# One expert's gather moved ahead of a down-projection block in an eight-expert mixture, with its two copies on the side engines

### What does this kernel compute?

```python
# cap 93 rows for each of 8 experts, HID 2048
probs = softmax(xf @ gate_w.T + gate_b)
topw, topi = top_k(probs, 2)
wm = where(routed, w_te, -1.0)
sel_w, sel_idx = top_k(wm.T, cap)          # which rows each expert takes
xg = xf[sel_idx]                           # the gather ("dispatch" in the kernel)
h = gelu(einsum('ecd,edh->ech', xg, w1) + b1)
out = einsum('ech,ehd->ecd', h, w2) + b2
of = zeros((T, D)).at[sel_idx].add(out * sel_w)
```

### What does the change do?

On TensorE `dispatch(e + 1)` stands ahead of `down(e, 1)` instead of behind it. On ScalarE and VectorE the matching copies stand ahead of `weights(n + 8)` instead of behind it. No operation is added or removed, no buffer and no wait is changed; `free` is a record of who last used each bank, and follows the new order.

```diff
@@ ScalarE, a_moe @@
                 gelu(e, 3)
+                if e + 1 < NE:
+                    dispatch(e + 1)
                 weights(n + 8)
                 if e + 1 < NE:
-                    dispatch(e + 1)
                     gathered_T(e + 1)
@@ TensorE, pe_moe @@
                 gelu(e, 3)
-                down(e, 1)
                 if e + 1 < NE:
                     dispatch(e + 1)
+                down(e, 1)
                 down(e, 2)
                 if e + 1 < NE:
                     gathered_T(e + 1)
```

### Where does the old version spend its time?

The page is one execution under the profiler, slowest core; times in us unless marked ns, Lnnn a source line. Parts: engine busy times, 40 slices in busy tenths (PEclk is TensorE's granted clock), DMA queues, the critical chain, the costliest instruction groups (busy, mean ns, idle before and its releaser), DMA issues.

```text
span 2156.3 us, 36026 instructions
## 1 busy us (share of the span) xinstructions
PE 2096.2 (97%) x13312; PEld 1956.7 (91%) x13312; DVE 1491.4 (69%) x3168; ACT 1119.2 (52%) x2999; POOL 869.1 (40%) x699
## 2 busy tenths in 40 slices
PE   8887999989999999999999999999999999999998
PEld 7766666677789999999999999999999999999997
DVE  8737988665366667767766677677666776776676
ACT  4534667624355455555554555555545555555464
POOL 0000000201165445555554555555545555555461
PEclk9888999999989999999999999999999999999999
DMA  6000899950131111123211111122111112221110
GB/s 215 1 28 11 301 333 332 272 188 1 34 120 63 63 63 63 63 65 107 81 63 63 63 63 63 65 104 83 63 63 63 63 63 66 106 81 63 60 45 24
DMA packets 89161, 201.15 MB, mean 93 GB/s; under 512 B 8196, under 2 KB 12580, under 8 KB 88985
## 3 DMA queue, kind: packets, MB, share of 16 engines
q1 hardware_dynamic: 86746, 196.28, 26.6%
q0 software_dynamic: 2240, 2.57, 0.5%
HBM read 196.31 MB, written 2.51 MB: 92 GB/s over the span
## 4 chain that ended last, share of the span: by engine, by line
PE 91%; DVE 4%; ACT 2%; DMA 1%; POOL 1%; issue 1%; SPq 0%; DVEq 0%; POOLq 0%; ACTq 0%
PE PS L54 82%; PE PS L53 5%; PE PS L57 4%; DMA YH<-y_rows,IH 1%; DMA X<-in_x 0%; DVE SM L107 0%; DVE OHs L68 0%; POOL SM L60 0%; DVE X L60 0%; POOL YL L125 0%; DVE OHd L69 0%; POOL YH L125 0%; ACT EE L88 0%; DVE JU L66 0%; DVE M L75 0%
## 5 line engine op out<-in xcount | busy, mean ns | idle before, releaser
L54 PE MATMUL PS<-ZH,WS 128*128 128x314 f32 x4096 | 946.5, 311 | 0.0
L54 PEld LDWEIGHTS PS<-ZH,WS 128*128 128x128 f32 x4096 | 692.2, 189 | 0.0
L54 PE MATMUL PS<-ZL,WS 128*128 128x314 f32 x2048 | 626.1, 306 | 0.0
L60 DVE TENSOR_TENSOR ACC<-ACC,PS 128x314 f32<-128x314 f32 x1008 | 476.6, 477 | 196.8 <-PE PS L54 186.8
L54 PEld LDWEIGHTS PS<-ZL,WS 128*128 128x128 f32 x2048 | 387.7, 189 | 0.0
L60 POOL TENSOR_TENSOR WS<-RAW,WS 128x512 fp32r<-128x512 f32 x256 | 326.1, 1294 | 117.0 <-ACT WS L88 117.0
L60 POOL TENSOR_TENSOR ZS<-ZS,ZQ 128x628 f32<-128x628 f32 x128 | 198.3, 1549 | 231.0 <-ACT ZQ L88 231.0
L60 POOL TENSOR_TENSOR ML<-MF,MH 128x400 fp32r<-128x400 f32 x124 | 130.7, 1054 | 364.5 <-ACT MH L88 364.5
L88 ACT ACTIVATE ZH<-PS,g1T 128x628 fp32r<-128x628 f32 x128 | 100.4, 785 | 313.8 <-PE PS L54 313.8
L88 ACT ACTIVATE EE<-EE,SM 125x100 f32<-125x100 f32 x640 | 233.0, 376 | 0.1
L88 ACT ACTIVATE MF<-PS 128x400 f32<-128x400 f32 x128 | 64.7, 505 | 315.9 <-PE PS L53 315.9
(11 more groups left out here) (354 smaller groups left out, 3565.3 us busy)
## 6 DMA issues: line engine op xcount, KB each, us to landing
RAW<-in_L_ffn_wz_w SPq DMA_DIRECT2D x66, 1024.0 KB, 5.9
RAW<-in_L_ffn_w SPq DMA_DIRECT2D x64, 1024.0 KB, 6.5
RAW<-in_L_ffn_Wq_w SPq DMA_DIRECT2D x32, 1024.0 KB, 8.6
CB<-c_rows SPq DMA_DIRECT2D x32, 195.3 KB
RAW<-in_L_gnn_W SPq DMA_DIRECT2D x4, 1024.0 KB, 15.9
RAW<-in_L_ffn_Wkv_w SPq DMA_DIRECT2D x4, 1024.0 KB, 15.2
RAW<-in_L_ffn_Wk_T SPq DMA_DIRECT2D x2, 1024.0 KB, 17.6
WB<-w_rows SPq DMA_DIRECT2D x6, 273.4 KB
```

What stands on the lines that cost most here:

```text
L54: return self.q.matmul(o, l, r, start=start, stop=stop)
L60: return Nothing() if self.q is None else self.q.tensor_tensor(out=o, in0=a, in1=b, op=op)
```

### How fast was the old version?

| | before |
|---|---|
| median of 3 runs | 2159.52 us (2158.04 to 2159.65) |
| time of the profiled execution | 2158.04 us |
| its span | 2156.3 us |
| mean granted TensorE clock | 0.982 |
| busy PE / PEld | 2096.2 us (97%) / 1956.7 us (91%) |
| busy DVE / ACT / POOL | 1491.4 us (69%) / 1119.2 us (52%) / 869.1 us (40%) |
| chain that ended last | PE 91%, DVE 4%, ACT 2%, DMA 1%, POOL 1% |

### What was expected?

TensorE was taken to bound the mixture between experts and everything behind it, the last gather's chain the stage's end. Waits of 8.7 us less 2.76 us gave 5.9 us: 2159.5 + 5.9 = 2165.4 us, range 2160.8 to 2171.0.

### What happened to the run time?

The edit cost 0.63% of the run time.

The changed kernel takes 2174.24 us (median of 4 runs, 2172.09 to 2175.50) against 2159.59 us before (4 runs, 2158.04 to 2163.32). The ratio is 1.0063, with a 95% interval of 1.0051 to 1.0076: slower by some 13.6 us by the ratio (the two medians are 14.65 us apart), where 5.9 us were forecast and 2171.0 us was the upper bound. Taken with 17 more executions the changed kernel took between 2169.58 and 2177.58 us, four times 2171.05 us or less.

What follows compares the result with a forecast made beforehand.

Steps and rivals of the forecast that it cites:

- That nothing could be won between experts, and that the wait for bank 7 opens: Mixture stage: TensorE has no idle time between experts, so moving dispatch only opens waits for ScalarE's gelu of block 3.
- The case for "not slower": Bank 7 waits 0.8 us for seven experts, mostly regained at the last gather: about 2161.5 us; within 0.2% 0.28, faster 0.07.
- That the two side engines have room: ScalarE and VectorE: copies put ahead of weights(n + 8) delay only blocks used an expert later; no time added.
- The size of the waits, 8.7 us: TensorE ahead of moved dispatches: about 1.4 us for five experts (7.0 us), about 0.85 us for the last two (1.7 us).
- The sum: Mixture stage: 8.7 us of TensorE waits less 2.76 us at the last gather, 5.9 us later at the end.
- The last gather, 2.76 us handed back: Stage end: last dispatch stands ahead of a 2.76 us down block, so GpSimd's gather begins only 5.9 us later.
- That the stage's delay passes to the end: Behind the mixture everything is bound by TensorE, so the stage's 5.9 us reach the kernel's end.

### Why was the prediction right in its direction and wrong in its size?

**The main cause.** The moved dispatch's first matmuls write two columns of bank 7 of PSUM, the memory that takes TensorE's results, and ScalarE still reads that bank in the gelu of block 3. TensorE, which had no idle time in this stage before, now stands still ahead of each of the seven moved dispatches: 1.41 or 1.42 us five times, 0.79 and 0.77 us. With the two columns put into a free bank and all else of the change kept, the kernel took 2157.07 us against 2161.83 us before on that chip; with the change as it is it took 2174.60 us against 2161.89 us. That wait, with the clock behind it, is the whole loss. The two columns lie among the 376 that the gelu reads, so the wait is needed whether one guards the bank or the addresses; two other columns of bank 7 were not tried. The Trainium skill, "PSUM — Partial Sum Buffer", section "PSUM bank collisions raise a hardware error", has the rule "Semaphore-guard PSUM by **bank × quadrant** (by bank is the simple version), not by address". The kernel's waits follow it; no run here shows what happens without them.

**That nothing could be won between experts, and that the wait for bank 7 opens: right.** In expert 4 of the kernel before the gelu ended at 342.81 and TensorE's transposes at 341.54, and the 2.76 us block that used to stand between the transposes and the dispatch was moved behind it. The case for "not slower" took waits of 0.8 us for all seven experts; five are 1.4 us. (Its own terms add up to 2161.3 us, not 2161.5.)

**That the two side engines have room: right as far as the runs can tell.** With TensorE's old order and only the side engines' lists changed the kernel took 2162.22 us against 2161.83 us.

**The size of the waits, 8.7 us: some 1.3 us too small.** The idle time in the rows after, 8.6 us, is what was forecast, but the distance from one dispatch to the next grows by more than the idle time: by 1.62 us for a wait of 1.41 us, where the clock does not fall. With throw-away matmuls in the waits, which keep the clock out of it, five experts grow by 1.6 us each and the last two by 0.83 and 1.04 us, together 9.95 us. The missing 0.2 us was in the row that the wait was counted from. The transposes' row ends at 341.05 + 0.49 = 341.54, but in the kernel before the next matmul starts 0.22 us ahead of that end:

```profile
341.05 0.49 PE L57 MATMUL PS<-ident,HS 94*128 94x94 f32 x4
...
341.32 0.45 PE L54 MATMUL PS<-HW,GEH 128*94 128x512 f32 x1
```

In a full stream the rows overlap by so much, and a wait takes that overlap away as well.

**The clock: the step that failed.** The sum gave each wait its own length and let the matmuls behind it go at full speed. In the trace of the change the clock falls to its lower level, 1.2 GHz, behind three of the seven waits (mean 0.69 in such a stretch of 5.5 us and 0.50 from 267 to 269 us, against 1.00 from 241 to 440 us before), and is back well before the next one. The 35 matmuls from one dispatch to the next transposes then take 10.70 us in place of 9.16 us. Three times that is 4.6 us, a third of the loss. In the times, filling the waits with matmuls gave back 3.1 us (2174.60 to 2171.48 us, on one chip). The trace before already had a fall behind an idle time of 3.91 us, ahead of the last combine (granted clock 0.68 in the 6 us from 444), and what a wait of 1.4 us would do was left out of sum and rivals. The Trainium skill, "TensorE: Matmul & The Clock Gate", section "Part 1: The HAM clock gate", says that the throttled state is the default and activity releases it, and that the same kernel measures another number of slow matmuls from run to run. The traces agree with the second: three of seven waits are followed by a fall in one and four of seven in another, of other experts.

**The last gather, 2.76 us handed back: half of it.** It was forecast that the end of the stage hangs on GpSimd's gather alone, so that a dispatch standing a block of 2.76 us earlier would give back all of it. From the last dispatch to the last combine (the matmuls that add in the last expert's rows) TensorE takes 46.22 us in place of 44.89 us, 1.33 us more, so only 1.43 us came back. VectorE's list shows why. Before, its additions of the gathered rows waited for the transfer:

```profile
437.62 3.10 DVE L60 TENSOR_TENSOR X<-X,YL 125x512 f32<-125x512 f32 x5 [1.37 <-DMA YH<-y_rows,IH]
```

After, they follow straight on the copies of the counts (gCL), which wait for a down block of the last expert and are late with it:

```profile
451.88 3.70 DVE L60 TENSOR_TENSOR gCL<-CT,gCH 125x628 fp32r<-125x628 f32 x5 [7.46 <-ACT gCH L88]
455.50 3.09 DVE L60 TENSOR_TENSOR X<-X,YL 125x512 f32<-125x512 f32 x5
```

The 1.37 us of that wait were all there was to win. TensorE's own wait for the last combine went from 3.91 us to 2.46 us.

**The account.** Forecast for the stage: 8.7 - 2.76 = 5.9 us. Measured: 9.95 (waits with the lost overlap) + 4.56 (clock) - 1.43 (gather) = 13.1 us, and the stage is 13.06 us longer. Of the 7.1 us that were missing, 4.6 are the clock, 1.3 the size of the waits and 1.3 the gather.

**That the stage's delay passes to the end: right.** The ratio of the times, 1.0063, is 13.6 us, and the stage is 13.06 us longer. With the waits filled the stage is 8.6 us longer and the time was 9.6 us over that of before. The trace alone would have misled: its span is 15.6 us longer, of which 4.8 us lie ahead of the first changed instruction. With TensorE's old order and only the side engines' lists changed, that start was as late (218.09 against 213.13) and the time was 2162.22 us, against 2161.83 us before. Why the stage starts early or late from one execution to the next was not followed up.

### What carries over to other kernels?

Before moving work forward on an engine, list the buffers that its first instruction takes and when their readers end; a bank that another engine still reads turns a full engine into a waiting one, even for two columns, and another bank can make the same order harmless (here 2157.07 us). Price a new pause of TensorE three times: by its idle time, by the overlap of matmuls that it breaks (0.2 us here), and by the stretch at half clock that may follow it. And where work on the way to the end is moved forward, measure the gap between its arrival and the next thing that ends there: no more than that comes back.

### What did the runs show of the hardware that was not expected?

Behind pauses of TensorE as short as 1.41 us the granted clock fell to half, 1.2 GHz, three times of seven in two traces and four times in a third (one of these behind 1.92 us); each fall cost 1.5 us on top of the pause. With throw-away matmuls in the pauses it stayed at 1.00 from 241 to 450 us. The two shorter pauses of 0.77 to 0.79 us had no fall behind them in any of the three traces that have them.
